# Three hidden units in flight and a later break in the shared expert of a cross-attention and mixture-of-experts kernel

## The edit

From unit 13 (WIDE) to unit 21 a third pair of banks, 6 and 7, holds a hidden unit, and TensorE makes the down part of unit n - 2 behind the hidden part of unit n, with no exception at the end of a group; unit 13 waits until the positions have been computed, since banks 6 and 7 hold the token counts until then. Outside that stretch the down part at the end of a group also comes one unit later. VectorE makes the first product of a group before it adds the last group's sums. Silu and product share one buffer of four units, and ScalarE no longer waits for an older product. The break moves from unit 20 to unit 22: two more units ahead of the slots, two fewer behind them.

```diff
--- before.py
+++ after.py
@@ -167,8 +167,7 @@
     xfT = sb("xfT", [P, DK, NT * P], stack=ffn)
     w12r = sb("w12r", [P, E, DK, 2 * HID], stack=ffn)
     w3s = sb("w3s", [P, SU, D], stack=ffn)
-    sil = sb("sil", [P, 2, GR], stack=ffn)
-    gsh = sb("gsh", [P, 2, GR], stack=ffn)
+    hbuf = sb("hidden_units", [P, 4, GR], stack=ffn)
     if nc.sbuf_bytes_remaining > att_end:
         ffn.enter_context(nc.sbuf_tensor("rest_of_att", [P, (nc.sbuf_bytes_remaining - att_end) // 4], F32))
     w12s = sb("w12s", [P, DK, 2, SH], stack=ffn)
@@ -400,7 +399,28 @@
 
     COUNT_AT = TQ - FIRST + 4
 
-    BREAK = SU * GB - SU // 2
+    BREAK = SU * GB - SU // 4
+    WIDE = COUNT_AT + 3
+
+    def hidden_pair(n):
+
+        if n < WIDE or n >= BREAK:
+            return n % 2
+        return (3, WIDE % 2, (WIDE + 1) % 2)[(n - WIDE) % 3]
+
+    def hidden_bank(n, w):
+
+        return bank[2 * hidden_pair(n) + w]
+
+    def down_after(n):
+
+        if n == BREAK - 1:
+            return range(n - 2, n + 1)
+        if n == SU * NG - 1:
+            return range(n - 1, n + 1)
+        if n in (0, WIDE, BREAK):
+            return ()
+        return (n - 2,) if WIDE < n < BREAK else (n - 1,)
 
     def beside(n):
 
@@ -977,10 +997,15 @@
 
         def hidden(g, u):
             n = SU * g + u
-            wait(pe, hid_ready, n - 1)
+            if n == WIDE:
+                pe.wait_ge(placed, 1)
+            elif WIDE < n < BREAK:
+                pe.wait_ge(hid_ready, n - 2)
+            else:
+                wait(pe, hid_ready, n - 1)
             for w in range(2):
                 for k in range(DK):
-                    last = mm_(bank[2 * (u % 2) + w][:, :], w12s[:, k, w, u * P:(u + 1) * P],
+                    last = mm_(hidden_bank(n, w)[:, :], w12s[:, k, w, u * P:(u + 1) * P],
                                xfT[:, k, bass.ds(g * GR, GR)], start=(k == 0), stop=(k == DK - 1))
             last.then_inc(hid_made, 1)
 
@@ -995,7 +1020,7 @@
             for j in range(4):
                 if j == 2 and beside_pair is not None:
                     turn_xf(beside_pair)
-                last = mm_(bank[4 + j // 2][:, (j % 2) * D:(j % 2 + 1) * D], gsh[:, u % 2, j * P:(j + 1) * P],
+                last = mm_(bank[4 + j // 2][:, (j % 2) * D:(j % 2 + 1) * D], hbuf[:, u % 4, j * P:(j + 1) * P],
                            w3s[:, u, :], start=(u == 0 and j % 2 == 0), stop=(u == SU - 1), skip_group_check=True)
             if u == SU - 1:
                 last.then_inc(ysh_made, 1)
@@ -1018,10 +1043,8 @@
             hidden(g, u)
             if now is not None:
                 project_o(now)
-            if u and n != BREAK:
-                down(g, u - 1, beside(n - 1))
-            if u == SU - 1 or n == BREAK - 1:
-                down(g, u)
+            for m in down_after(n):
+                down(*divmod(m, SU), beside(m) if m < n else None)
 
         pe.wait_ge(w12s_loaded, 32)
         for n in range(BREAK):
@@ -1236,8 +1259,7 @@
                 copy_logits()
                 make_scores()
             act.wait_ge(hid_made, n + 1)
-            wait(act, hid_ready, n - 1)
-            a(sil[:, n % 2, :], bank[2 * (n % 2)][:, :], ACT.Silu).then_inc(sil_ready, 1)
+            a(hbuf[:, n % 4, :], hidden_bank(n, 0)[:, :], ACT.Silu).then_inc(sil_ready, 1)
             if beside(n - 1) is not None:
                 copy_xfT(beside(n - 1))
 
@@ -1252,7 +1274,7 @@
         def slot_silu(s, p):
             act.wait_ge(rh_made, s + 1)
             wait(act, rg_ready, s - 1)
-            a(sil[:, p, 0:HID], bank[2 + p][:, 0:HID], ACT.Silu).then_inc(rsil_ready, 1)
+            a(hbuf[:, p, 0:HID], bank[2 + p][:, 0:HID], ACT.Silu).then_inc(rsil_ready, 1)
 
         def copy_result(s, p, before):
             act.wait_ge(ry_made, s + 1)
@@ -1490,7 +1512,7 @@
             n = SU * g + u
             dve.wait_ge(sil_ready, n + 1)
 
-            v.tensor_tensor(gsh[:, u % 2, :], sil[:, u % 2, :], bank[2 * (u % 2) + 1][:, :], ALU.mult).then_inc(hid_ready, 1)
+            v.tensor_tensor(hbuf[:, n % 4, :], hbuf[:, n % 4, :], hidden_bank(n, 1)[:, :], ALU.mult).then_inc(hid_ready, 1)
 
         def add_shared(g):
             dve.wait_ge(ysh_made, g + 1)
@@ -1532,9 +1554,9 @@
         def shared_product():
 
             nonlocal hid
+            product(hid // SU, hid % SU)
             if hid % SU == 0 and hid:
                 add_shared(hid // SU - 1)
-            product(hid // SU, hid % SU)
             hid += 1
 
         while beside(hid) is not None:
@@ -1656,7 +1678,7 @@
         def slot_product(s, p):
             dve.wait_ge(rsil_ready, s + 1)
             wait(dve, ry_made, s - 1)
-            v.tensor_tensor(rgT[:, p, :], sil[:, p, 0:HID], bank[2 + p][:, HID:], ALU.mult).then_inc(rg_ready, 1)
+            v.tensor_tensor(rgT[:, p, :], hbuf[:, p, 0:HID], bank[2 + p][:, HID:], ALU.mult).then_inc(rg_ready, 1)
 
         def slot(s, i, c):
             if inside(s):
```

## The computation

```python
# x: (2, 1024, 256), ctx: (2, 64, 256)
x = x + xattn(ctx, layernorm(x))           # 8 heads of 64
xf = layernorm(x)                          # 2048 tokens x 256
shared = (silu(xf @ sw1) * (xf @ sw2)) @ sw3           # 256 -> 1024 -> 256, every token
scores = sigmoid(xf @ router_w)                        # 16 experts
gates = scores at the top 2 of scores + expert_bias, 0 elsewhere
routed = sum_e (silu(xf @ rw1[e]) * (xf @ rw2[e])) @ rw3[e] * gates[:, e]   # 256 -> 256 -> 256
out = x + shared + routed
```

## Baseline

| what | value |
|---|---|
| time, median of 3 | 879.34 us (878.54 to 879.36) |
| profiled execution: time, span | 881.1 us, 879.4 us |
| TensorE matmuls, busy | 818.0 us, 93% of the span |
| VectorE busy | 486.0 us, 55% |
| ScalarE busy | 343.0 us, 39% |
| GpSimd busy | 327.7 us, 37% |
| chain that ended last | TensorE 78%, VectorE 6%, issue 5%, GpSimd 4% |
| indirect scatter, time of its issues | 607.95 to 648.8 us |
| indirect gather, time of its issues | 811.9 to 856.2 us |
| first matmul of the slots, first unit behind them | 672.41 us, 809.35 us |

### One profiled run, no edit

One profiled execution on the slowest core, in us unless ns is written; L12 is line 12 of the kernel. 1 busy time (PEld: TensorE's weight loads), 2 busy tenths in 40 slices (PEclk: granted clock), 3 DMA queues, 4 the chain that ended last, 5 costly groups with the idle time before them and its releaser, 6 DMA issues.

```text
span 879.4 us, 13186 instructions
## 1 busy us (share of the span) xinstructions
PE 818.0 (93%) x4329; PEld 499.1 (57%) x4330; DVE 486.0 (55%) x904; ACT 343.0 (39%) x652; POOL 327.7 (37%) x250
## 2 busy tenths in 40 slices
PE   5999988999999999999999999999669999999996
PEld 2444354545545454545554446755336999998554
DVE  2887767766675757675672377656112433432442
ACT  2545354555646455655646321121001333333101
POOL 2100044366665555465666843302730000000670
PEclk9999999999999999999999999999979999999999
DMA  3015600000000000000002002590520232222440
GB/s 109 25 37 173 216 1 1 13 13 13 13 3 13 12 14 13 13 13 13 13 13 73 13 25 61 194 308 31 197 84 15 88 95 89 89 94 68 125 137 24
DMA packets 55253, 55.99 MB, mean 64 GB/s; under 512 B 11810, under 2 KB 50340, under 8 KB 55204
## 3 DMA queue, kind: packets, MB, share of 16 engines
q1 hardware_dynamic: 50980, 46.96, 17.0%
q0 software_dynamic: 3072, 8.39, 2.9%
q10 hardware_dynamic: 1152, 0.00, 0.1%
HBM read 36.60 MB, written 18.67 MB: 63 GB/s over the span
## 4 chain that ended last, share of the span: by engine, by line
PE 78%; DVE 6%; issue 5%; POOL 4%; another core or an unknown queue 2%; ACT 2%; DVEq 2%; DMA 1%; ACTq 0%; POOLq 0%
PE bank L840 11%; PE bank L705 10%; PE bank L983 10%; PE bank L814 10%; PE bank L1048 10%; PE bank L768 6%; PE bank L998 5%; PE bank L1057 5%; PE bank L823 3%; POOL acc L639 2%; PE bank L894 2%; PE bank L752 2%; PE bank L849 1%; PE bank L1038 1%
## 5 line engine op out<-in xcount | busy, mean ns | idle before, releaser
L1160 ACT ACTIVATE prob<-bank,zero 128x512 f32<-128x512 f32 x256 | 160.2, 687 | 127.0 <-PE bank L823 121.3
L1361 DVE TENSOR_REDUCE mx<-bank 128x1 f32<-128x512 f32 x256 | 164.9, 686 | 61.5 <-PE bank L768 59.1
L639 POOL TENSOR_TENSOR acc<-acc,prob 128x1024 f32<-128x1024 f32 x64 | 152.2, 2378 | 30.1 <-ACT prob L1160 23.0
L840 PE MATMUL bank<-prob,vn 128*64 128x512 f32 x576 | 134.2, 601 | 0.6 <-DVE on L1426 0.6
L983 PE MATMUL bank<-xfT,w12s 128*128 128x512 f32 x256 | 115.9, 598 | 1.8 <-DVE yn L1509 1.1
L681 POOL DMA_INDIRECT slot_result<-slot_results,posi x32 | 30.6, 956 | 176.8 <-DMA slot_results<-yo 163.1
L1048 PE MATMUL bank<-xsT,w_slot 128*128 128x128 f32 x752 | 91.9, 275 | 1.0 <-ACT xsT L1250 1.0
L1048 PEld LDWEIGHTS bank<-xsT,w_slot 128*128 128x128 f32 x752 | 89.2, 191 | 6.0 <-ACT xsT L1250 1.6
L998 PE MATMUL bank<-w3s,gsh 128*128 128x256 f32 x256 | 64.7, 397 | 17.5 <-DVE gsh L1493 17.5
L645 POOL TENSOR_TENSOR acc<-acc,tail 128x1024 f32<-128x1024 f32 x16 | 38.0, 2376 | 115.1 <-DVE tail L1409 115.1
L1240 ACT ACTIVATE sil<-bank 128x512 f32<-128x512 f32 x32 | 18.9, 597 | 156.3 <-PE bank L983 107.2
(11 more groups left out here) (161 smaller groups left out, 1088.1 us busy)
## 6 DMA issues: line engine op xcount, KB each, us to landing
w12r<-in_L_ffn_routed_w SPq DMA_DIRECT2D x32, 256.0 KB
slot_rows<-zrow SPq DMA_DIRECT2D x47, 128.0 KB, 1.9
xsl<-slot_rows SPq DMA_DIRECT2D x47, 128.0 KB, 2.0
slot_results<-yo SPq DMA_DIRECT2D x47, 128.0 KB, 1.7
w3r<-in_L_ffn_routed_w SPq DMA_DIRECT2D x16, 256.0 KB
rec<-row_sum_reciprocals SPq DMA_DIRECT2D x28, 128.0 KB, 2.9
xin<-in_x SPq DMA_DIRECT2D x16, 128.0 KB, 2.1
w12s<-in_L_ffn_shared_w SPq DMA_DIRECT2D x2, 1024.0 KB, 7.0
```

The costliest lines, as they stand in the source:

```text
L639: g.tensor_tensor(acc[:, m % 2, :, :], acc[:, m % 2, :, :], prob[:, (n + kt) % PROBS, :, :], ALU.add).then_inc(summed, 1)
L840: last = mm_(bank[O_BANK][rows, :], vn[:, kt, b, (2 * j + h) * DH:(2 * j + h + 1) * DH], prob[:, n % PROBS, h, :], start=(kt == 0), stop=( ...
L1160: a(prob[:, n % PROBS, h, :], bank[2 * (n % 2) + h][:, :], ACT.Exp, bias=bias).then_inc(probs_ready, 1)
L1361: v.tensor_reduce(mx[:, h, t, c:c + 1], ring_bank(u)[:, :], AX.X, ALU.max).then_inc(ring_used, 1)
```

## Forecast, written ahead of the run

TensorE was taken as the limit except for two holes during the scatter; of 18.6 us lost, 5.5 were expected to stay, a gain of about 13 us, giving 866.5 us, range 858 to 876.

## Timing with the edit

The edit hardly moved the run time (-0.4%).

| | before | after |
|---|---|---|
| time, median of 6 | 879.57 us (878.54 to 880.65) | 876.08 us (875.26 to 877.08) |
| ratio after to before | | 0.996, 95% interval 0.9947 to 0.9973 |
| span of the profiled execution | 879.4 us | 875.3 us |
| first slot matmul | 672.41 us | 678.80 us |
| first unit behind the slots | 809.35 us | 815.74 us |

The kernel is faster by 3.5 us, 0.4%, which is little but clear of the noise. The profiled execution splits that up: the slots begin 6.4 us later with two units more ahead of them, take 136.9 us as before, and the stretch behind them is 10.5 us shorter. Two units are worth 10.3 us at TensorE's undisturbed pace (5.16 us from one unit to the next), so almost 4 us were won ahead of the slots and nothing elsewhere.

A forecast was written before the change was run, and what follows sets the result against it.

The forecast's parts named there:

- two holes of 7.13 and 7.72 us: TensorE idles twice for a product during the scatter, and the eight down matmuls behind each take 3.78 us instead of 1.89.
- the loss at 18.6 us: Holes and slow matmuls on TensorE during the scatter: 7.13 + 7.72 + 2 x 1.89 = 18.6 us.
- a ScalarE that could do unit 16 right behind unit 15: During the scatter, ScalarE does unit 16 directly after unit 15, and the second hole closes too.
- 5.5 us of the loss: Expected remainder of the 18.6 us, set between the two ScalarE cases, for a gain of about 13 us.
- The second case: ScalarE held again from 637; TensorE runs dry after some 3.5 us, a hole of about 12 stays, gain some 4 us.
- the second hole: TensorE's hole lasting until ScalarE and VectorE are released near 653.6 us; closes if unit 16 directly follows unit 15.
- ScalarE was said to be held up while the indirect DMAs run: Late Silus at 635.93 and 653.66 us, read as ScalarE held during the scatter; the change does not remove that.
- The first hole: At a group's end, with only the down part left; two hidden parts, 7.09 us, run in its place and close it.
- The change was to give TensorE more to do meanwhile: While ScalarE is held up during the scatter, the new order gives TensorE further work.
- Two units moved ahead of the slots: They cost as much ahead of the slots as they save behind, about 2 x 5.2 us.
- The small hole near the last gather: A hole of 2.69 us near the last gather, said to stay.

## Looking back

### Why the prediction was wrong: it counted on 13 us, and 3.5 came

The direction was right, and so was the place: TensorE lost two holes of 7.13 and 7.72 us during the scatter, because the Silu was late. The step that failed is the size of what stays. The prediction set the loss at 18.6 us, weighed two cases, a ScalarE that could do unit 16 right behind unit 15 and one that is held again, and expected 5.5 us of the loss to stay, a figure between the two. The second case came true almost to its number: it was given a gain of some 4 us, and 3.5 were measured. About 14.7 of the 18.6 us stayed (18.6 less the 3.9 won ahead of the slots). By the trace of the changed kernel without its scatter it is 16 us; most of the difference is that the sum of 18.6 had left out the hidden part behind the second hole, which ran slow too, 4.70 us instead of 3.60.

Main cause of the measured outcome: while GpSimd scatters the tokens with 32 indirect DMAs, TensorE's signals, by which the other engines learn that matmuls are done, arrive later and later, up to 20 us late, and they catch up only behind the last DMA, which had landed by 650.3 us before the change and 650.5 after it. From the Silu of unit 15 (635.93 before, 628.25 after) to about 652 to 654 us, nothing that waits for TensorE goes on, in either order. The new order lets TensorE do one hidden part more before it is out of work, 3.4 us, and no more. Without the scatter the changed kernel takes 861.49 us, 14.6 less; with a pause of 11.7 us in the middle of the scatter 866.33, almost 10 less, although the scatter ends later. With the new order alone and the break left at unit 20 it takes 876.84, so the order makes the whole gain; with the break alone at unit 22, 880.28, no gain.

Point by point:

- ScalarE was said to be held up while the indirect DMAs run: the cause was near, the engine was not. Eight small copies put on ScalarE during the hold ran at once at 628.73, and the Silu behind them waited to 650.75. ScalarE is free; TensorE's signal is missing. Nor did either engine wait for a block of instructions: in the changed kernel no packet moved on a queue of instructions between 605.5 and 661.5 us, and TensorE had resumed at 655.19. VectorE's sum of a group waits for TensorE in the same way, from about 641 to 653.57 before the change.
- The first hole was to close: it did, and TensorE was busy for 25.22 of the 25.33 us from 614.67 to 640.
- The second was to close if ScalarE did unit 16 right behind unit 15: it could not. The signals come in the order of TensorE's instructions, and the 32 instructions from the hidden part of unit 15 to that of unit 16 took from 628.25 to 652.11 to be signalled, 0.75 us each on average.
- The change was to give TensorE more to do meanwhile: it does so only up to a number of instructions. From 640 the matmuls of one hidden part, which wait for no other engine, start one by one with gaps up to 2.21 us. With the same columns cut into twice the matmuls TensorE stopped at 628.5 and the kernel took 886.19 us. There it had issued 64 matmuls and weight loads behind the hidden part of unit 14, whose Silu had started 0.7 us before; the 65th came at 629.26. The Trainium skill's page "Advanced Engine Details and Errata", section Sequencer and Instruction Queues, lists a queue depth of 64 for TensorE on trn2; the count of 64 in the trace agrees. That this queue is what filled up rests on the count alone and is not shown otherwise. By this reading more units in flight, the idea of the change, win nothing beyond that limit, with which the prediction had not reckoned.
- Two units moved ahead of the slots were to cost what they save behind: right, 10.3 us ahead and 10.5 behind. The small hole near the last gather was to stay: right, 2.62 us after 2.69. It stands beside GpSimd's other 32 indirect DMAs, and the Silu there is late in the same way; no run took that gather away.

What the runs leave open is why the signals are late. The profile models the ends of matmuls, so the runs do not tell whether the matmuls themselves end late and the records show them too early, or only their signals are late. They also do not say what in the indirect DMAs does it: all 32 were left out or interrupted together. And every timed execution comes with spans and clocks from records; whether the recording of TensorE's many instructions takes part in the delay was not tested.

### What to carry to other kernels

When an engine starts late and the trace names no releaser, look which of its waits are late before adding buffers: here every wait on TensorE was late and no wait on another engine. A few small instructions ahead of the wait, free of other engines, tell whether the engine is held or its signal is. And where the delay is tied to a burst of indirect DMAs, break the burst up, and do not put TensorE work of many short instructions beside it: more work in flight won 3.5 us, a pause in the scatter almost 10 more, and twice as many matmuls for the same columns lost 10. What the best pause is, or whether fewer and longer instructions would help, was not run.

### What the runs showed of the hardware

- With indirect DMAs issued from GpSimd one every 1.27 us, TensorE's signals fell behind some 14 to 19 us into the burst in the changed kernel (unit 14 on time at 621.74, unit 15 late at 628.25, first issue at 608.09) and were up to 20 us late, and 27 with the hidden matmuls halved, where the signal due 14 us into the burst was already 6.7 us late. The last DMA had landed at about 650 us, and they were on time again within some 4 us of it; behind a pause they stayed on time for 12 us of the next burst.
- TensorE got some 64 instructions (matmuls and weight loads) ahead of the last one that had been signalled: 64 with the hidden matmuls halved, when it stopped at 628.5 us, and 63 in the changed kernel, when the Silu of unit 16 started at 652.11 (51 at that point with the eight copies on ScalarE, where TensorE had just been let go). At that limit it issued about one per 1.1 us: eleven steps from 640.20 to 652.79 us in the changed kernel, 1.14 us each.
- The same hidden part took 3.62 us as 16 matmuls of 256 columns and 3.60 us as 8 of 512 where nothing disturbed it.
- A granted clock of 0.63, a mean over the levels of 1.2 and 2.4 GHz, stood from 640 to 655 us, where TensorE was busy 5.31 of 15.2 us; the eight down matmuls right behind took 3.75 us instead of 1.89.
- No packet moved on a queue of instructions from 605.5 to 661.5 us in the changed kernel, while TensorE ran, stopped and resumed.
